# The vector of biases on ACT's queue, and conv1's weights ahead of conv2's: a graph layer on eight cores

## The chip, the cores and the metric

The kernel runs on all 8 cores of one Trainium2 chip. Each core takes 4 of 32 graphs, and the cores do not talk to each other. A core has five engines: PE (TensorE, matrix products; its weight loads are listed as PEld), DVE (VectorE), ACT (ScalarE), POOL (GpSimd) and SP (SyncE, which here only issues transfers). SP and ACT each have a hardware queue for transfers, GpSimd a software one; all three feed the same 16 DMA engines of the core. The metric is the device time in microseconds (us) of the slowest core, lower is better.

## The reference

The input x has 32 graphs of 256 nodes with 128 features, the mask adj is 256 x 256 for each graph. What is computed:

```python
h = relu(layernorm(x))                     # over the 128 features
# the layer, on h:
c  = relu(bn1(conv1(h)))                   # conv1: 128x128, one tap
xc = relu(bn2(conv2(c)) + h)               # conv2: 17 taps along the nodes
s  = h @ w_se.T + b_se                     # 3 values per node
A  = exp(-|s_n - s_m|^2) * adj
x_nmp = A @ relu(h @ w_msg.T + b_msg)
gi = concat(xc, x_nmp) @ w_ih.T + b_ih ;  gh = h @ w_hh.T + b_hh
r, z = sigmoid(gi_r + gh_r), sigmoid(gi_z + gh_z)
n = tanh(gi_n + r * gh_n)
out = x + (1 - z) * n + z * h
```

The biases and the eight vectors of the two batch norms, 16 columns of 128 values in all, are what the kernel calls `vcol`.

## The kernel before, in words

A core holds 1024 tokens (4 graphs of 256 nodes) as 8 tiles of 128 tokens. There is no scheduler: each engine has a program of its own, written by hand in the order in which it runs (`@block.sync`, `gpsimd`, `scalar`, `vector`, `tensor`), and engines meet only at semaphores. An instruction that waits holds up everything behind it on its engine.

**Loads.** SP issues two of the four x groups (L212), then conv2's weights `w2_raw` (17 taps, 1088 KB, L213), conv1's `w1_sb` (64 KB, L214), the gates' `wg_raw`, the mask and x by channels. ACT issues the other two x groups (L356) and the message weights `wm_sb` (L357). GpSimd issues `vcol` (8 KB, 128 rows of 16 values, L234) ahead of its first memset. The profile leaves digits out of names, so `w_raw<-w` is `w2_raw` and `w_sb<-w` is `w1_sb`.

**Start, up to conv1.** DVE takes statistics of x groups 0 and 1 (L516), then waits for `vcol` (L640) and computes `tmp_c`, the variance plus epsilon of the batch norms (L641). Behind it in DVE's program stand the moments, the statistics of groups 2 and 3, and the normalization (L539). POOL waits for `vcol` too, builds `bias_diag`, a diagonal of the message bias (L250, L251), and then the reciprocal roots (L256, L260). PE warms up with 14 matmuls of ones (L879), then adds the message bias to PSUM (L781), which needs `bias_diag`, transposes x (L765) and runs conv1 (L770), which needs `w1_sb`. ACT evacuates h (L372) and conv1's output (L379).

**Sums of taps.** conv2 is done by a scheme of differences over the nodes that needs 20 sums of taps beside the 17 taps. They are formed when `w2_raw` has landed: POOL L264 and L265, DVE L668 and, from both, L670. DVE then rounds a third of the gate weights (L673), splits h (L546) and forms the first differences of conv1's output (L552). Every operand of the large products is split into a rounded part (`_hi`) and its remainder (`_lo`), and a product is three matmuls (L755).

**After.** POOL builds the distance features from L290 on, DVE transposes them at L700, and distances, affinities, aggregation, conv2 and the gates follow, up to the stores of the three pieces of the output.

Of the kernel before, what the change touches and what calls it, by code (L numbers as in the profile page):

```python
# [54 lines left out]
def gnn_layer(nc, x_tok, x_chan, mask_t, vec_col, w1, w2, wg, wm, out):  # L55
# [3 lines left out]
    with ctx:  # L59
        def sb(name, shape, dt=f32):  # L60
            return ctx.enter_context(nc.sbuf_tensor(name, shape, dt))

        def sem(name):
            return ctx.enter_context(nc.semaphore(name))


        vcol = sb("vcol", [P, NVEC])
        w1_sb, wm_sb = sb("w1_sb", [P, P]), sb("wm_sb", [P, MSGW])
# [60 lines left out]
        s_vec, s_w1, s_wm, s_w2, s_wg, s_mask, s_res = (  # L129
            sem(n) for n in ("s_vec", "s_w1", "s_wm", "s_w2", "s_wg", "s_mask", "s_res"))  # L130
# [35 lines left out]
        def group_tiles(g):  # L166
            return slice(g * GROUP, (g + 1) * GROUP)
# [40 lines left out]
        @block.sync  # L208
        def _(sp):
            for g in (0, 2):  # L210
                at = group_tiles(g)
                sp.dma_start(xt[:, at], x_tok[:, at]).then_inc(s_x[g], 16)  # L212
            sp.dma_start(w2_raw[:, 0:TAPS], w2).then_inc(s_w2, 16)  # L213
            sp.dma_start(w1_sb[:], w1).then_inc(s_w1, 16)  # L214
            sp.dma_start(wg_raw[:], wg).then_inc(s_wg, 16)
            sp.dma_start(mask[:], mask_t).then_inc(s_mask, 16)
            sp.dma_start(res[:], x_chan).then_inc(s_res, 16)

            for q, at in enumerate(PIECES[:-1]):
                sp.wait_ge(y_done, q + 1)  # L220
                sp.dma_start(out[:, at], final[:, at]).then_inc(s_out[q], 16)
            for q in range(len(PIECES)):
                sp.wait_ge(s_out[q], 16)

        @block.gpsimd
        def _(pool):
            links = [0]

            def link(ins):
                links[0] += 1  # L230
                ins.then_inc(pool_chain, 1)
                pool.wait_ge(pool_chain, links[0])

            pool.dma_start(vcol[:], vec_col).then_inc(s_vec, 16)  # L234

            link(pool.memset(ident[:], 0.0))
            pool.affine_select(out=ident[:], in_=ident[:], compare_op=ALU.not_equal, fill=1.0, base=0,
# [115 lines left out]
        def _(act):  # L353
            for g in (1, 3):
                at = group_tiles(g)
                act.dma_start(xt[:, at], x_tok[:, at]).then_inc(s_x[g], 16)  # L356
            act.dma_start(wm_sb[:], wm).then_inc(s_wm, 16)  # L357
            def norm_last():

                act.wait_ge(mean_done, 1)  # L360
                last_tiles = range(TILES - GROUP, TILES)
                for q, t in enumerate(last_tiles):
                    act.activation(xt[:, t], xt[:, t], ACT.Identity, bias=minus_mean[:, q]).then_inc(ctr_done, 1)  # L363
                act.wait_ge(rstd_done, 2)
                for q, t in enumerate(last_tiles):
                    act.wait_ge(ctr_done, q + 1)
                    act.activation(xt[:, t], xt[:, t], ACT.Copy, scale=rstd[:, t]).then_inc(xa_done, 1)
# [611 lines left out]
```

## Time and profile before

| | |
|---|---|
| time, median of 3 runs | 72.75 us (72.68 to 72.98) |
| span of the profiled execution, slowest core | 71.3 us |
| median less that span | 1.45 us |
| spans of the 8 cores | 67.0 to 71.3 us |
| busy, of 71.3 us | DVE 54.1, PE 47.8, POOL 45.4, ACT 31.1 us |
| DMA | 4.52 MB, 1909 packets |

The profiled execution is not one of the three timed ones by name: its span runs from the first to the last instruction of the slowest core, and the 1.45 us between it and the median stand for what lies around. A profile row gives an instruction group with its line, its operands and, in brackets, how long its engine had idled before it and for whom. The chain that ended last is followed backward from the last instruction, at each step to what released it. Times in the timelines are from the start of a core's span.

### The profile page before, as it was taken

The page shows a single profiled execution, that of the slowest core. Times are in us where ns is not written, and L with a number is a line of the kernel's source. Part 1 is how long each engine was busy: PE and PEld are TensorE (multiplying, and loading weights), DVE is VectorE, ACT ScalarE, POOL GpSimd, SP SyncE. Part 2 cuts the span into 40 slices and gives each one's busy share as a digit, 9 for nine tenths or more (in the row PEclk, how much of TensorE's full clock was granted, in tenths as well). Part 3 has the DMA queues.
Part 4 walks back from the last instruction along what each step waited for, and adds up shares of the span by engine and source line. Part 5 has one row for each costly group of instructions (what it writes and reads, how often), then busy time and mean ns, then how long its engine had stood idle before and what let it go on. Part 6 is the DMA issues. An engine that isn't in the chain of part 4 may idle for free.

```text
span 71.3 us, 844 instructions; the slowest of 8 cores (67.0 to 71.3 us)
## 1 busy us (share of the span) xinstructions
PE 47.8 (67%) x278; PEld 41.6 (58%) x278; DVE 54.1 (76%) x87; ACT 31.1 (44%) x57; POOL 45.4 (64%) x56
## 2 busy tenths in 40 slices
PE   4940079999953819999089997006299999998000
PEld 4930045858823719999078995005299987996000
DVE  1030288998999999359999999999999633489860
ACT  0700015469739959749153921800009037192500
POOL 4700198926998999999719999999300000869900
PEclk9999755589999999999999999997555899999995
DMA  0959989972000000000000000000000000000214
GB/s 2 242 65 310 292 266 336 322 276 99 2 0 0 0 5 9 0 0 0 0 0 5 0 0 0 0 0 0 0 0 0 9 0 0 5 0 0 102 51 141
DMA packets 1909, 4.52 MB, mean 63 GB/s; under 512 B 224, under 2 KB 1264, under 8 KB 1648
## 3 DMA queue, kind: packets, MB, share of 16 engines
q1 hardware_dynamic: 1296, 4.00, 18.3%
q10 hardware_dynamic: 576, 0.46, 2.2%
q0 software_dynamic: 32, 0.01, 0.5%
q8 instruction: 2, 0.03, 0.2%
q14 instruction: 3, 0.02, 0.1%
HBM read 3.94 MB, written 0.52 MB: 63 GB/s over the span
## 4 chain that ended last, share of the span: by engine, by line
DVE 28%; PE 27%; issue 13%; POOL 11%; DMA 10%; ACT 6%; DVEq 1%; POOLq 0%
PE bank L755 19%; DMA vcol<-vec_col 10%; PE bank L781 5%; DVE quart_dif L556 5%; DVE xc L573 4%; DVE aff_lo L600 4%; DVE factor L705 2%; DVE quart_lo L567 2%; PE bank L765 2%; DVE half_dif L552 2%; DVE w_lo L691 2%; DVE xc L588 2%; POOL sq L295 2%; ACT h_hi L375 1%; ACT w_hi L443 1%
## 5 line engine op out<-in xcount | busy, mean ns | idle before, releaser
L755 PE MATMUL bank<-quart_hi,w_hi 128*128 128x256 f32 x40 | 11.8, 294 | 3.7 <-DVE quart_lo L562 2.0
L755 PE MATMUL bank<-quart_hi,w_lo 128*128 128x256 f32 x40 | 11.4, 285 | 0.0
L755 PE MATMUL bank<-quart_lo,w_hi 128*128 128x256 f32 x40 | 11.4, 285 | 0.0
L755 PEld LDWEIGHTS bank<-quart_hi,w_hi 128*128 128x128 f32 x40 | 7.5, 188 | 4.7 <-DVE quart_lo L562 2.4
L346 POOL TENSOR_TENSOR quart_dif<-w_raw,quart_dif 128x256 f32<-128x256 f32 (+1 forms) x3 | 3.1, 1035 | 10.8 <-ACT w_raw L435 10.8
L755 PEld LDWEIGHTS bank<-quart_lo,w_hi 128*128 128x128 f32 x40 | 7.6, 189 | 0.0
L755 PEld LDWEIGHTS bank<-quart_hi,w_lo 128*128 128x128 f32 x40 | 7.5, 188 | 0.0
L781 PE MATMUL bank<-bias_diag,ones 128*128 128x396 f32 (+1 forms) x6 | 4.1, 821 | 4.9 <-POOL bias_diag L251 4.9
L755 PE MATMUL bank<-aff_hi,msg_hi 128*128 128x256 f32 x8 | 3.0, 378 | 6.1 <-DVE aff_lo L600 6.1
L272 POOL TENSOR_TENSOR w_lo<-w_raw,w_hi 128x512 fp32r<-128x512 f32 (+1 forms) x4 | 6.8, 1702 | 0.3 <-ACT w_hi L443 0.3
L321 POOL TENSOR_TENSOR mask<-aff,mask 128x512 f32<-128x512 f32 x3 | 4.9, 1642 | 2.0 <-ACT aff L409 2.0
L755 PEld LDWEIGHTS bank<-aff_hi,msg_hi 128*128 128x128 f32 x8 | 2.0, 254 | 6.6 <-issue 6.6
L600 DVE TENSOR_TENSOR aff_lo<-mask,aff_hi 128x512 fp32r<-128x512 f32 x4 | 5.7, 1449 | 0.0
L443 ACT ACTIVATE w_hi<-w_raw 128x1024 fp32r<-128x1024 f32 (+2 forms) x6 | 5.2, 861 | 0.0
L781 PEld LDWEIGHTS bank<-bias_diag,ones 128*128 128x128 f32 x6 | 1.7, 329 | 5.9 <-POOL bias_diag L251 5.2
L423 ACT ACTIVATE xc_hi<-xc 128x512 fp32r<-128x512 f32 x2 | 1.2, 632 | 7.4 <-DVE xc L588 7.4
L613 DVE SCALAR_TENSOR_TENSOR w_raw<-w_raw,ghn 128x256 f32<-128x256 f32 (+1 forms) x3 | 2.8, 935 | 2.0 <-ACT w_raw L429 2.0
L879 PE MATMUL bank<-ones 128*128 128x128 f32 x14 | 3.4, 432 | 1.0 <-DVE ones L635 1.0
L363 ACT ACTIVATE xt<-xt,minus_mean 128x128 f32<-128x128 f32 x2 | 0.7, 394 | 7.1 <-DVE minus_mean L533 7.1
L879 PEld LDWEIGHTS bank<-ones 128*128 128x128 f32 x14 | 3.1, 330 | 1.0 <-DVE ones L635 1.0
L250 POOL TENSOR_SCALAR bias_diag<-ident,vcol 128x128 f32<-128x128 f32 x1 | 0.4, 378 | 5.2 <-DMA vcol<-vec_col 5.2
L409 ACT ACTIVATE aff<-bank 128x512 f32<-128x512 f32 x4 | 2.2, 597 | 3.4 <-PE bank L799 3.4
(129 smaller groups left out, 171.5 us busy)
## 6 DMA issues: line engine op xcount, KB each, us to landing
w_raw<-w SPq DMA_DIRECT2D x1, 1088.0 KB, 10.5
mask<-mask_t SPq DMA_DIRECT2D x1, 1024.0 KB, 14.2
wg_raw<-wg SPq DMA_DIRECT2D x1, 576.0 KB, 12.2
res<-x_chan SPq DMA_DIRECT2D x1, 512.0 KB, 13.0
xt<-x_tok SPq DMA_DIRECT2D x2, 128.0 KB, 3.7
xt<-x_tok ACTq DMA_DIRECT2D x2, 128.0 KB, 3.9
out<-xt SPq DMA_DIRECT2D x1, 256.0 KB, 2.0
out<-xt SPq DMA_DIRECT2D x1, 128.0 KB, 2.0
```

The lines of the kernel that those rows point to most:

```text
L272: pool.tensor_tensor(w2_lo[:, at], w2_raw[:, at], w2_hi[:, at].bitcast(f32), ALU.subtract)\
L321: pool.tensor_tensor(mask[:, b], aff[:, b], mask[:, b], ALU.mult).then_inc(aff_done[b], 1)
L346: pool.tensor_tensor(half_h[:, at], tz[:, at], half_h[:, at], ALU.mult).then_inc(zh_done, 1)
L409: act.activation(aff[:, b], bank[B_DIST[b]][:], ACT.Exp).then_inc(exp_done, 1)
L443: act.activation(w2_hi[:, at], w2_raw[:, at], ACT.Copy).then_inc(w2_hi_done, 1)
L556: dve.tensor_tensor(quart_dif[:, c], evens(*half_seq(c), QROW), twice(odds(*half_seq(c), QROW)), ALU.subtract).then_inc(qd_done, 1)
L573: dve.tensor_tensor(phases(xc[:], c), two(p_sum), phases(h[:], c), ALU.add).then_inc(xs_done, 1)
L600: dve.tensor_tensor(aff_lo[:, b], mask[:, b], aff_hi[:, b].bitcast(f32), ALU.subtract).then_inc(afl_done, 1)
L613: dve.scalar_tensor_tensor(tr[:, at], tr[:, at], 1.0, ghn[:, at], ALU.add, ALU.mult).then_inc(rg_done, 1)
L755: last = pe.matmul(out_, w, x, start=first and q == 0, stop=last_ and q == len(pairs) - 1)
L781: pe.matmul(o, ones[:], bias_diag[:].unsqueeze(1).to_broadcast([P, nt, MSGW]), start=True, stop=False)
L879: pe.matmul(bank[B_WARM][:, 0:P], ones[:], ones[:], start=True, stop=True)
```

## The change

Three edits. The issue of `vcol` moves from the head of GpSimd's program to ACT's queue, behind the two x groups and ahead of the message weights. On SP conv1's weights are issued before conv2's. No wait and no operand changes, so the computation is the same.

```diff
             for g in (0, 2):
                 at = group_tiles(g)
                 sp.dma_start(xt[:, at], x_tok[:, at]).then_inc(s_x[g], 16)
+            sp.dma_start(w1_sb[:], w1).then_inc(s_w1, 16)
             sp.dma_start(w2_raw[:, 0:TAPS], w2).then_inc(s_w2, 16)
-            sp.dma_start(w1_sb[:], w1).then_inc(s_w1, 16)
             sp.dma_start(wg_raw[:], wg).then_inc(s_wg, 16)
...
-            pool.dma_start(vcol[:], vec_col).then_inc(s_vec, 16)
...
             for g in (1, 3):
                 at = group_tiles(g)
                 act.dma_start(xt[:, at], x_tok[:, at]).then_inc(s_x[g], 16)
+            act.dma_start(vcol[:], vec_col).then_inc(s_vec, 16)
             act.dma_start(wm_sb[:], wm).then_inc(s_wm, 16)
```

On SP, at the start of its program, this stood before and stands now (`w_raw` is conv2's, `w_sb` conv1's weights):

```order
 L208 UNCONDITIONAL_BRANCH
 L212 DMA xt<-x_tok 128x256 x2
-L213 DMA w_raw<-w 128x2176
-L214 DMA w_sb<-w 128x128
+L213 DMA w_sb<-w 128x128
+L214 DMA w_raw<-w 128x2176
 L215 DMA wg_raw<-wg 128x1152
 L216 DMA mask<-mask_t 128x2048
```

The two loads have changed places; what is behind them has not moved.

On ACT, at the start of its program, before:

```order
L352 UNCONDITIONAL_BRANCH
L356 DMA xt<-x_tok 128x256 x2
L357 DMA wm_sb<-wm 128x132
L363 ACT_TABLE_LOAD
L363 ACTIVATE xt<-xt,minus_mean 128x128 x2
```

and now, with line numbers two lower up to the new line and one lower from there on:

```order
L350 UNCONDITIONAL_BRANCH
L354 DMA xt<-x_tok 128x256 x2
L355 DMA vcol<-vec_col 128x16
L356 DMA wm_sb<-wm 128x132
L362 ACT_TABLE_LOAD
L362 ACTIVATE xt<-xt,minus_mean 128x128 x2
```

The vector's load is third in the queue, and the message weights and the table load stand one place later. On GpSimd the row of the load is gone and nothing else is different; on PE and DVE nothing moves.

## Rows read from the trace of the kernel before

**Rows 1.** The page's chain that ended last, by line, slowest core (3), share of span.

```profile
PE bank L755 19%; DMA vcol<-vec_col 10%; PE bank L781 5%; DVE quart_dif L556 5%; DVE xc L573 4%; DVE aff_lo L600 4%; DVE factor L705 2%; DVE quart_lo L567 2%; PE bank L765 2%; DVE half_dif L552 2%; DVE w_lo L691 2%; DVE xc L588 2%; POOL sq 
```

**Rows 2.** Spans and mean granted clocks of three cores.

```profile
core 0: 68.5 us, clock 0.882
...
core 3: 71.3 us, clock 0.892
...
core 7: 71.3 us, clock 0.886
```

**Rows 3.** Timeline, core 3, DMA issues: start us, us, queue, line.

```profile
1.22 0.74 POOL L234 DMA_DIRECT2D vcol<-vec_col  x1 [0.79 <-POOLq L972]
1.64 0.42 SPq L213 DMA_DIRECT2D w_raw<-w  x1
1.65 0.45 ACTq L357 DMA_DIRECT2D wm_sb<-wm  x1
```

**Rows 4.** Timeline, core 3: start us, us, engine, line, operation, [idle before <-releaser].

```profile
8.48 0.17 DVE L641 TENSOR_SCALAR tmp_c<-vcol 128x2 f32<-128x2 f32 x1 [4.21 <-DMA vcol<-vec_col]
...
10.47 0.69 ACT L363 ACTIVATE xt<-xt,minus_mean 128x128 f32<-128x128 f32 x2 [7.05 <-DVE minus_mean L533]
...
12.24 1.32 POOL L264 TENSOR_TENSOR w_raw<-w_raw 128x512 f32<-128x512 f32 x1 [0.28 <-DMA w_raw<-w]
...
17.31 1.27 DVE L552 TENSOR_TENSOR half_dif<-c 128x548 f32<-128x548 f32 x1 [0.19 <-ACT c L379]
```

**Rows 5.** Timeline, core 7.

```profile
8.86 0.17 DVE L641 TENSOR_SCALAR tmp_c<-vcol 128x2 f32<-128x2 f32 x1 [4.24 <-DMA vcol<-vec_col]
...
12.67 1.27 POOL L264 TENSOR_TENSOR w_raw<-w_raw 128x512 f32<-128x512 f32 x1 [0.33 <-DMA w_raw<-w]
...
17.43 1.53 DVE L552 TENSOR_TENSOR half_dif<-c 128x548 f32<-128x548 f32 x1
...
31.70 0.71 DVE L700 STREAM_TRANSPOSE feat_t<-feat 128x512 f32<-128x512 f32 x1 [2.26 <-POOL feat L308]
```

**Rows 6.** Timeline, core 0.

```profile
5.30 0.17 DVE L641 TENSOR_SCALAR tmp_c<-vcol 128x2 f32<-128x2 f32 x1
...
10.49 1.77 POOL L264 TENSOR_TENSOR w_raw<-w_raw 128x512 f32<-128x512 f32 x1 [1.72 <-DMA w_raw<-w]
...
11.40 1.99 PE L770 MATMUL bank<-h,w_sb 128*128 128x512 f32 x4 [1.14 <-DMA w_sb<-w]
...
14.84 1.52 DVE L552 TENSOR_TENSOR half_dif<-c 128x548 f32<-128x548 f32 x1
...
28.93 0.71 DVE L700 STREAM_TRANSPOSE feat_t<-feat 128x512 f32<-128x512 f32 x1 [2.09 <-POOL feat L308]
```

**Rows 7.** DMA issues, core 3: KB each, median us from issue to landing.

```profile
w_raw<-w SPq DMA_DIRECT2D x1, 1088.0 KB, 10.5
...
wm_sb<-wm ACTq DMA_DIRECT2D x1, 66.0 KB, 10.7
w_sb<-w SPq DMA_DIRECT2D x1, 64.0 KB, 10.5
vcol<-vec_col POOLq DMA_DIRECT2D x1, 8.0 KB, 7.2
```

**Rows 8.** Landing of the four x transfers, core 3, then core 7.

```profile
DMA to landing us min/median/max: 2.6/3.8/5.0
...
DMA to landing us min/median/max: 3.0/3.3/3.7
```

**Rows 9.** DMA queues between 7 and 8 us, core 3: packets, MB, share.

```profile
q1 hardware_dynamic: 36, 0.31, 103.1%
q10 hardware_dynamic: 29, 0.02, 7.6%
```

**Rows 10.** DMA packets, core 0: 3.8 to 4.6 us, then 4.6 to 5.2 us.

```profile
DMA packets 72, 0.20 MB, mean 248 GB/s; under 512 B 18, under 2 KB 53, under 8 KB 53
...
DMA packets 33, 0.18 MB, mean 298 GB/s; under 512 B 4, under 2 KB 13, under 8 KB 13
```

## The prediction

> **What bounds the kernel now.** I read the page's chain first. It starts with one transfer: the wait for the vector of biases holds 10% of the span of the slowest core, the third largest entry of the chain [rows 1]. Then the spans of the cores: 71.3 us on cores 3 and 7, 68.5 us on core 0 [rows 2]. The reader should ask what core 0 did not have to wait for. The timelines tell. GpSimd issues the vector at 1.22 us [rows 3] and it lands 7.2 us later [rows 7]; DVE reaches L641 at 8.48 us on core 3 after 4.21 us of idling, at 8.86 us on core 7, but at 5.30 us on core 0 [rows 4 to 6]. Everything in normalization stands behind L641.
>
> The second gate is the load of conv2's weights. POOL's L264 begins when they have landed: 12.24, 12.67 and 10.49 us on cores 3, 7 and 0 [rows 4 to 6]. The next question is which gate closes last. I take L552, the first difference over conv1's output, as the meter. On core 0, where the vector is early, L552 comes at 14.84, that is 4.35 us after L264 [rows 6]; on core 3 it comes at 17.31, 5.07 after L264 and 8.83 after L641 [rows 4]. So core 0 was held by the weights, core 3 by the vector, and if core 3 had been held by the weights alone it would have had L552 at 12.24 + 4.35 = 16.59, only 0.72 us sooner. For core 7 it is 12.67 + 4.35 = 17.02 against 17.43, or 0.41 us [rows 5]. After L552 little differs: 68.5 - 14.84 = 53.7 us on core 0, 71.3 - 17.31 = 54.0 on core 3, 71.3 - 17.43 = 53.9 on core 7 [rows 2, 4 to 6]. The most that an early vector can bring is therefore some tenths, not the 4.21 us of the wait.
>
> The profiled execution spans 71.3 us; the median of the three timed runs is 72.75, so 1.45 us lie around the span, and I add them to every sum.
>
> **The change, part by part.** *GpSimd's issue goes.* It took 0.74 us on POOL [rows 3]. POOL then idles until the vector lands, so this saves nothing by itself.
>
> *ACT issues one DMA more.* One costs 0.45 us [rows 3]. It moves the message weights' issue and the table load behind it by that much. ACT's first activation comes at 10.47 us after 7.05 us of idling [rows 4], which hides it. Were that cover gone, it would cost 0.45.
>
> *When the vector lands.* The trace does not show this transfer on ACT's queue, so I bound it. From below: not before the x transfer ahead of it, which lands 5.0 us after an issue at about 1.2 us on core 3, at 6.2 us, and 3.7 us after on core 7, at 4.9 us [rows 8]. From above: what stands in that place of the queue now, issued at 1.65 us, is the message weights, and they take 10.7 us, to 12.35 [rows 3, 7]. Both have 128 rows; the vector's are only shorter. Why do 66 KB take as long as the 1088 KB of conv2's weights, 10.5 us [rows 7]? Because the two queues take turns row by row: between 7 and 8 us SP's queue moved 36 packets of 0.31 MB and ACT's 29 of 0.02 MB [rows 9]. A short row waits for a long one each time. So what counts is how many of the vector's 8 rows per engine (128 over 16 engines) and its completion meet rows of conv2's weights. After the change conv1's weights, 8 short rows per engine, stand ahead in SP's queue. If both queues stood level, they would pair off with the vector's. They don't: on core 0 SP had started 19 + 20 = 39 long packets by 5.2 us (72 - 53 and 33 - 13) when ACT had started 9 of the message weights' (13 - 4), a lead of 30 packets, about 2 per engine [rows 10]. So I count 2 turns at the long price. A turn on the slowest engine is, estimated from x's landing to that of the weights, (12.2 - 6.2) / 8 = 0.75 us on core 3 and (12.6 - 4.9) / 8 = 0.96 us on core 7 [rows 4, 5, 8]. With 0.3 us for the short turns (an estimate) the vector lands at 6.2 + 0.3 + 1.5 = 8.0 us on core 3, 0.45 us sooner than now, and at 4.9 + 0.3 + 1.9 = 7.1 on core 7, 1.7 sooner.
>
> The Trainium skill (DMA: Bandwidth & Descriptors, Queues, rings and completion order) says that an engine changes between queues at packet boundaries and drains a packet of some 9 to 17 descriptors from one before it turns to the other. By that the vector would need one turn, not eight. The rows speak for turns of a single row, 36 against 29; what the rule would make of the time is the second rival's.
>
> *Conv2's weights come later.* 64 KB are now ahead of them in their queue, and the vector's rows beside them. Now conv1's weights are issued one slot, some 0.4 us, after conv2's and both take 10.5 us [rows 3, 7]: they cost about 0.4 us of the queue. By bytes alone it would be 72 KB at the 0.33 MB per us of the queues [rows 9], 0.2 us. I take 0.4 and keep 0.1 to 0.9 as ends. It moves L264, and all that stands on it.
>
> *Conv1's weights come several us sooner.* On core 0 conv1 waited 1.14 us for them [rows 6], but its matmuls were done by 13.4 us and DVE came to L552 only at 14.84, held by the tap sums that conv2's weights gate. Nothing gained, on this account or from an earlier message product.
>
> *The sum.* Core 3: the vector's branch gives 17.31 - 0.45 = 16.86, the weights' branch 12.24 + 0.4 + 4.35 = 16.99; the later one is 0.3 sooner than now, 71.0 us. Core 7: 17.43 - 1.7 = 15.7 against 12.67 + 0.4 + 4.35 = 17.42, no change, 71.3. Core 0: 0.4 later, 68.9. The slowest core stays at 71.2 us, and with 1.45 that is 72.6 us.
>
> **The rivals.** *Slower: the vector's rows take turns with the long ones.* Should SP's queue lead by more than 2 rows, each further turn costs 0.75 to 0.96 us on the slowest engine. The vector's branch overtakes the weights' on core 3 from the third turn on. With 4 turns the vector lands at 9.5 us on core 3, 1.0 later than now: 73.7 us. With all 8 it lands with conv2's weights as the message weights do now, 12.35 instead of 8.46: 3.9 later, 76.6 us. For it: the message weights, in the same place of the same queue, do just that today [rows 7]. Against it: the short rows that now stand ahead in SP's queue. The decisive point is the lead of SP's queue at the vector's last row. Chance 0.28, mostly the milder form.
>
> *Faster: the vector lands on x's heels and the weights are hardly delayed.* Then it is there at 5 to 6.5 us and only the weights gate. Core 0 shows the shortest way from L264 to L700, the transpose of the distance features: 28.93 - 10.49 = 18.44 us [rows 6]; on core 7 it is 31.70 - 12.67 = 19.03 [rows 5]. With a delay of 0.1 us core 7 gains 0.5, and the time is 72.2 us; at best, with none, 72.1. The packet rule of the Trainium skill (DMA: Bandwidth & Descriptors) would bring the vector in this way. For it: on core 0 it lands at 5.3 even now. Chance 0.32, as landings vary between executions too, and a shorter idle stretch of PE may spare it a spell at half clock.
>
> *The change of queue does nothing.* Then vector and weights land as now and the time stays 72.75; I count it with the forecast, at 0.40 together, with a range of its own of 72.4 to 73.0.
>
> **How the numbers follow.** Forecast 72.6 us. A measurement of this kernel can tell about 0.5% (0.36 us) from no change. The range reaches from the fast rival with a little more, 71.8, to the slow one with 4 turns, 73.8; the full form of the slow rival and a larger gain are left out. Faster by over 0.5%: 0.32; within: 0.40; slower: 0.28.
>
> **What would show it.** In the profile after: the vector's time to landing, issued at about 1.65 us: 5.5 to 6.5 us for the forecast, 3.5 to 4.5 for the fast rival, 8 to 11 for the slow one. L641 against x's landing says the same. Conv2's weights issued at 2.1 should land about 0.4 later than now, and the gap from L264 to L552 should fall to about 4.4 us on the slow cores; POOL's L264 rather than the vector should head the chain. The forecast is wrong if the vector lands after 9 us on any core, if the weights land no later, or if what follows L552 changes by more than half a us.

## The result

The changed kernel takes 73.85 us in the median of four runs, against 72.8 for the kernel before. The ratio is 1.015 with a 95% interval of 1.010 to 1.020: slower by about 1.0 us. The forecast was 72.6, its range ended at 73.8. In some executions a part of the cores runs longer than in the rest; medians here are over all executions, ratios leave such executions out, and no ratio is given where too few are left. The profile of the changed kernel, spans of the cores (core, us from first to last instruction, granted clock):

```profile
core 0: 70.9 us, clock 0.887
...
core 3: 71.5 us, clock 0.888
...
core 5: 72.0 us, clock 0.867
...
core 7: 71.9 us, clock 0.839
```

The slowest core is now core 5, at 72.0 us; before it was 71.3 [rows 2]. That execution took 73.81 us, so 1.8 us lie around the span. The profile page's chain of the kernel after, by line, and below it the first steps of the chain in order of time (start us, us, what), core 5:

```profile
PE bank L754 18%; DMA vcol<-vec_col 11%; DVE xt L538 5%; DVE xc L572 4%; DVE aff_lo L599 4%; POOL w_lo L270 4%; POOL w_raw L267 2%; DVE quart_lo L566 2%; DVE factor L704 2%; POOL wg_lo L266 2%; DVE xc L587 2%; DVE w_lo L690 2%; POOL sq_a L2
...
1.65 7.79 DMA vcol<-vec_col
...
9.62 0.38 POOL bias_diag L248
...
10.93 0.99 POOL rstd L258
...
12.62 2.95 DVE xt L538 x4
...
17.44 1.51 POOL wg_lo L266
```

The vector's transfer still heads the chain, with 11% in place of 10% [rows 1]. It is issued by ACT at 1.65 and takes 7.8 us; GpSimd's took 7.2 on core 3 [rows 7]. The wait of DVE for it is in the timelines, core 5 and then core 3 (start us, us, engine, line, operation, idle before it and for whom). The lines answer to [rows 4 to 6]; L640, L262 and L551 are what L641, L264 and L552 were:

```profile
9.46 0.17 DVE L640 TENSOR_SCALAR tmp_c<-vcol 128x2 f32<-128x2 f32 x1 [4.83 <-DMA vcol<-vec_col]
...
12.86 1.40 POOL L262 TENSOR_TENSOR w_raw<-w_raw 128x512 f32<-128x512 f32 x1
...
18.55 0.99 DVE L551 TENSOR_TENSOR half_dif<-c 128x548 f32<-128x548 f32 x1 [0.46 <-ACT c L378]
...
5.50 0.17 DVE L640 TENSOR_SCALAR tmp_c<-vcol 128x2 f32<-128x2 f32 x1 [1.10 <-DMA vcol<-vec_col]
...
12.58 1.78 POOL L262 TENSOR_TENSOR w_raw<-w_raw 128x512 f32<-128x512 f32 x1 [3.62 <-DMA w_raw<-w]
...
16.93 1.52 DVE L551 TENSOR_TENSOR half_dif<-c 128x548 f32<-128x548 f32 x1
```

Here both outcomes stand side by side. On core 3 the vector is there at 5.5 us and conv2's weights gate: POOL waits 3.62 us for them, and L551 follows by 4.35 us. On core 5 the vector comes at 9.46 us, and everything hangs on it: 18.55 - 9.46 = 9.09 us to L551. DMA issues of the two cores (KB each, us from issue to landing), core 5 and then core 3:

```profile
w_raw<-w SPq DMA_DIRECT2D x1, 1088.0 KB, 9.1
...
w_sb<-w SPq DMA_DIRECT2D x1, 64.0 KB, 4.4
vcol<-vec_col ACTq DMA_DIRECT2D x1, 8.0 KB, 7.8
...
w_raw<-w SPq DMA_DIRECT2D x1, 1088.0 KB, 10.4
...
w_sb<-w SPq DMA_DIRECT2D x1, 64.0 KB, 3.7
vcol<-vec_col ACTq DMA_DIRECT2D x1, 8.0 KB, 3.8
```

Conv1's weights and the vector have the same number of rows, stand in the same place of their queues and are issued together. On core 3 they land within 0.2 us of each other. On core 5 the vector is 3.4 us later than the weights. The queues show where it was. DMA packets of core 5 from 5.4 to 8.7 us, by size and by queue (packets, MB, share of 16 engines):

```profile
DMA packets 220, 0.86 MB, mean 262 GB/s; under 512 B 35, under 2 KB 119, under 8 KB 134
...
q1 hardware_dynamic: 110, 0.82, 82.4%
q10 hardware_dynamic: 110, 0.05, 7.1%
```

and of core 3 from 4.5 to 5.7 us:

```profile
DMA packets 10, 0.09 MB, mean 73 GB/s; under 512 B 0, under 2 KB 0, under 8 KB 0
```

On core 5 SP's and ACT's queues moved 110 packets each, one for one. Of the 220, 35 are under 512 B: the vector's last rows of 64 B and completions, which trickle between conv2's rows of 8.5 KB; most of ACT's others are rows of the message weights, 528 B each. The starts in the trace show the order: of the 84 rows of 528 B that ACT's queue moved in this window, 70 are followed by the start of a row of conv2's weights 25 ns later (to within 2.5 ns), where 8 to 10 are at other distances between 65 and 175 ns. So a turn is one row. On core 3 no row of the vector was left after 4.5 us.

A transfer has landed when its last engine is done, and the trace has one completion for each of the 16. On core 3 fifteen of the vector's completions came by 5.0 us and the last at 5.5. On core 5 eleven came by 5.9 us and the others at 7.0, 7.1, 7.1, 7.8 and 9.4; on core 7 thirteen by 5.7 and the others at 7.7, 8.1 and 9.7. The vector is late on a few engines only, and the slowest sets the time.

Over the eight cores, from every core's landings in the two profiled executions (us from the span's start, lowest, mean, highest):

| | before | after |
|---|---|---|
| last x group | 4.9, 5.3, 6.2 | 4.5, 5.0, 5.6 |
| vector of biases | 5.3, 7.2, 8.8 | 5.4, 7.5, 9.7 |
| conv1's weights | 11.0, 11.7, 13.0 | 5.3, 6.0, 7.4 |
| conv2's weights | 10.3, 11.2, 12.6 | 10.3, 11.7, 12.5 |
| first half difference (L552, then L551) | 14.8, 16.1, 17.4 | 16.2, 17.3, 18.8 |

### The profile page after: what moved, and what is told of

The parts are those of the page before. It is cut to its first block, busy times and chain, and to the rows that moved or that the text cites. A ratio compares the mean times of both kernels' runs of the same rounds, so it can differ in the third digit from the quotient of the medians.

```text
span 72.0 us, 844 instructions; the slowest of 8 cores (67.3 to 72.0 us)
## 1 busy us (share of the span) xinstructions
PE 49.8 (69%) x278; PEld 43.0 (60%) x278; DVE 53.8 (75%) x87; ACT 31.2 (43%) x57; POOL 45.0 (62%) x55
## 4 chain that ended last, share of the span: by engine, by line
DVE 30%; POOL 21%; PE 18%; issue 13%; DMA 11%; ACTq 1%; DVEq 1%; ACT 1%; POOLq 0%
PE bank L754 18%; DMA vcol<-vec_col 11%; DVE xt L538 5%; DVE xc L572 4%; DVE aff_lo L599 4%; POOL w_lo L270 4%; POOL w_raw L267 2%; DVE quart_lo L566 2%; DVE factor L704 2%; POOL wg_lo L266 2%; DVE xc L587 2%; DVE w_lo L690 2%; POOL sq_a L292 2%; DVE quart_dif L555 2%; POOL rstd L258 1%
## 5 line engine op out<-in xcount | busy, mean ns | idle before, releaser
L754 PE MATMUL bank<-quart_hi,w_hi 128*128 128x256 f32 x40 | 12.9, 322 | 3.4 <-issue 1.8
L754 PE MATMUL bank<-quart_lo,w_hi 128*128 128x256 f32 x40 | 12.5, 313 | 0.0
L754 PE MATMUL bank<-quart_hi,w_lo 128*128 128x256 f32 x40 | 12.5, 313 | 0.0
L754 PEld LDWEIGHTS bank<-quart_hi,w_hi 128*128 128x128 f32 x40 | 8.7, 217 | 4.4 <-issue 4.2
L344 POOL TENSOR_TENSOR quart_dif<-w_raw,quart_dif 128x256 f32<-128x256 f32 (+1 forms) x3 | 3.1, 1035 | 10.3 <-ACT w_raw L434 10.3
L754 PEld LDWEIGHTS bank<-quart_hi,w_lo 128*128 128x128 f32 x40 | 8.8, 219 | 0.0
L754 PEld LDWEIGHTS bank<-quart_lo,w_hi 128*128 128x128 f32 x40 | 8.7, 217 | 0.0
L270 POOL TENSOR_TENSOR w_lo<-w_raw,w_hi 128x512 fp32r<-128x512 f32 (+1 forms) x4 | 7.7, 1947 | 0.0
L566 DVE TENSOR_TENSOR quart_lo<-quart_dif,quart_hi 128x544 fp32r<-128x544 f32 x3 | 4.3, 1448 | 0.0
L538 DVE TENSOR_SCALAR xt<-xt,moments,rstd 128x128 f32<-128x128 f32 x6 | 3.6, 661 | 0.5 <-POOL rstd L258 0.5
```

Of the source, the lines that this page charges most:

```text
L270: pool.tensor_tensor(w2_lo[:, at], w2_raw[:, at], w2_hi[:, at].bitcast(f32), ALU.subtract)\
L344: pool.tensor_tensor(half_h[:, at], tz[:, at], half_h[:, at], ALU.mult).then_inc(zh_done, 1)
L538: dve.tensor_scalar(xt[:, t], xt[:, t], moments[:, t, 0:1], rstd[:, t], ALU.subtract, ALU.mult)\
L566: dve.tensor_tensor(flat(quart_lo[:, c, 1:3]), flat(quart_dif[:, c]), flat(quart_hi[:, c, 1:3]).bitcast(f32), ALU.subtract).then_inc(ql_do ...
L754: last = pe.matmul(out_, w, x, start=first and q == 0, stop=last_ and q == len(pairs) - 1)
```

## The experiments

The theory is that of the turns: SP's and ACT's queues alternate row by row on each DMA engine, and a short transfer is late where its last rows meet rows of conv2's weights. The first rival is that the swap of the weights costs the time by itself; the second that the vector's last engine is slow on any queue, or that bytes decide.

| kernel | us, median (runs) | before, same chip | ratio, interval | vector lands, lowest to highest |
|---|---|---|---|---|
| vector on ACT, weights not swapped | 77.04 (4), lowest 75.82 | 72.83 | | 10.5 to 11.6 |
| weights swapped only | 72.64 (12) | 72.83 | 0.999, 0.993 to 1.004 | 5.5 to 6.6 |
| vector at the head of ACT's queue | 75.02 (6) | 72.83 | 1.035, 1.029 to 1.040 | 3.4 to 4.3 |
| the same, weights swapped | 72.92 (12) | 72.83 | 1.005, 1.000 to 1.010 | 3.4 to 4.4 |
| changed kernel, more short rows on SP | 72.91 (4) | 72.90 | | 5.8 to 6.8 |
| changed kernel, 8 KB more on ACT | 78.07 (6), lowest 76.80 | 72.90 | | 10.6 to 12.8 |
| vector inside conv1's load | 72.74 (6) | 72.90 | | 5.8 to 6.8 |
| the same, early split of h | 72.56 (6) | 72.90 | | 5.9 to 7.7 |
| vector inside conv1's load, mask later | 72.59 (12) | 72.47 | 1.003, 0.997 to 1.009 | 5.8 to 8.0 |
| changed kernel again | 73.80 (4), lowest 72.66 | 72.47 | | 5.7 to 10.1 |

**One part alone: the vector on ACT's queue.**

```diff
-            pool.dma_start(vcol[:], vec_col).then_inc(s_vec, 16)
+            act.dma_start(vcol[:], vec_col).then_inc(s_vec, 16)   # behind ACT's x groups
```

> The vector is on ACT's queue behind x, but conv1's weights stay behind conv2's, so no short rows stand ahead in SP's queue. Theory of the turns (each row of the vector that meets a row of conv2's weights waits one long turn, 0.75 to 0.96 us on the slowest engine): all 8 rows and the completion meet long rows, the vector lands at 10 to 12.5 us on the slow cores and the time is 75.5 to 77 us. Rival (the loss came from conv1's weights ahead of conv2's, which land 0.46 us later on the mean, and the vector's last engine is slow on any queue): the vector lands as in the changed kernel, 5.5 to 9.7 us, conv2's weights at 11.2 on the mean as before, and the time is 72.6 to 73.0.

The loss is the largest but one of the study: 77.04 us in the median and 75.82 in the lowest run, so at least 3.0 us above the 72.83 of the kernel before. DMA issues and timeline of core 1:

```profile
w_raw<-w SPq DMA_DIRECT2D x1, 1088.0 KB, 8.8
...
vcol<-vec_col ACTq DMA_DIRECT2D x1, 8.0 KB, 9.0
...
10.64 0.17 DVE L640 TENSOR_SCALAR tmp_c<-vcol 128x2 f32<-128x2 f32 x1 [5.48 <-DMA vcol<-vec_col]
...
14.05 1.40 POOL L262 TENSOR_TENSOR w_raw<-w_raw 128x512 f32<-128x512 f32 x1
...
20.10 1.81 DVE L551 TENSOR_TENSOR half_dif<-c 128x548 f32<-128x548 f32 x1
```

8 KB take 9.0 us where 1088 KB take 8.8: the vector lands with conv2's weights, within 0.2 us. Its rows meet long rows: of the 90 rows of 64 B that ACT's queue moved on this core between 5.5 and 8.5 us, 72 are followed by the start of a row of conv2's weights 7 ns later, where 4 to 13 are at distances between 47 and 157 ns. POOL's L262 has no wait in brackets; the weights have long landed and POOL comes 3.41 us after L640. The rival's 72.6 to 73.0 is out.

**The other part alone: the swap.**

```diff
+            sp.dma_start(w1_sb[:], w1).then_inc(s_w1, 16)
             sp.dma_start(w2_raw[:, 0:TAPS], w2).then_inc(s_w2, 16)
-            sp.dma_start(w1_sb[:], w1).then_inc(s_w1, 16)
```

> Only conv1's weights move ahead of conv2's; the vector stays with GpSimd. Theory of the turns: GpSimd's queue carries one data packet and one completion per engine, and these now meet short rows rather than long ones, so the vector lands at 5 to 6.5 us; conv2's weights land 0.4 us later than before; time 72.2 to 72.8. Rival (conv1's weights ahead are the loss): the vector is unchanged at 5.3 to 8.8 us and the time is that of the changed kernel, 73.5 to 74.

No difference that can be measured, at 0.999. The swap is not the loss. GpSimd's vector now lands at 5.5 to 6.6 us on all cores, where it had come at up to 8.8. Timeline of the slowest core, 4:

```profile
5.58 0.17 DVE L641 TENSOR_SCALAR tmp_c<-vcol 128x2 f32<-128x2 f32 x1 [0.52 <-DMA vcol<-vec_col]
...
12.21 1.79 POOL L264 TENSOR_TENSOR w_raw<-w_raw 128x512 f32<-128x512 f32 x1 [3.17 <-DMA w_raw<-w]
...
16.57 1.52 DVE L552 TENSOR_TENSOR half_dif<-c 128x548 f32<-128x548 f32 x1
```

L552 follows L264 by 4.36 us, and on the other seven by 4.29 to 4.35: conv2's weights gate everywhere. DVE idles 0.52 us for the vector in place of up to 4.24 [rows 5], and the time has not moved. Conv2's weights landed at 11.3 us on the mean of this profile, not the expected 0.4 us later than the 11.2 before. The two parts together say that the vector's place on ACT's queue costs at least 3.0 us by itself and about 1.0 us with conv1's weights ahead of conv2's: the swap takes back most of what the other part costs.

**The vector first in ACT's queue, without and with the swap.**

```diff
-            pool.dma_start(vcol[:], vec_col).then_inc(s_vec, 16)
...
+            act.dma_start(vcol[:], vec_col).then_inc(s_vec, 16)
             for g in (1, 3):
                 at = group_tiles(g)
                 act.dma_start(xt[:, at], x_tok[:, at]).then_inc(s_x[g], 16)
```

> The vector is issued by ACT ahead of its two x groups, conv1's weights stay behind conv2's. Theory of the turns: its rows meet only x's 1 KB rows, it lands at 2.5 to 3.5 us on every core; ACT's x groups land 0.2 to 0.4 us later; then conv2's weights alone gate, L552 follows POOL's first tap sum by 4.35 us on every core, and the time is 72.0 to 72.4. Rival (the slowest engine decides whatever the queue): the vector still lands after 5 us on some cores and the time is 72.6 to 73.

> As the kernel with the vector at the head of ACT's queue, but conv1's weights ahead of conv2's. With the vector out of the way this prices the swap by itself. Theory of the turns: conv2's weights land 0.4 us later and the time is that much above the kernel with the vector at the head, 72.4 to 72.8. Rival (the swap is most of the loss): 73.3 to 74.

The first of these was expected to be the best kernel and is 3.5% slower. The vector lands early, as expected, but the last x group does not. Kernel with the vector at the head, core 5: DMA issues, landing of the four x groups, and the wait of DVE:

```profile
w_raw<-w SPq DMA_DIRECT2D x1, 1088.0 KB, 10.5
...
vcol<-vec_col ACTq DMA_DIRECT2D x1, 8.0 KB, 2.7
...
DMA to landing us min/median/max: 2.5/4.2/10.6
...
12.29 0.48 DVE L515 BATCH_NORM_STATS2 stats<-xt 128x6 f32<-128x128 f32 x2 [5.56 <-DMA xt<-x_tok]
```

The last x group takes 10.6 us where it took 5.0 or 3.7 [rows 8]. My expectation priced nine short rows ahead of x at 0.2 to 0.4 us. They cost 7 us on this core, where x had landed 3.8 us after its issue before, and 5 us on the mean of the cores, since they push x's rows out of step: what stands third in ACT's queue meets what stands third in SP's, and that is conv2's weights. With the swap the third in SP's queue is short, x lands at 6.1 to 7.8 us, and 2.1 us of time come back (75.02 to 72.92). The vector is early here and GpSimd issues nothing, so the loss is that of the same turns with another victim. The second kernel was to price the swap with the vector out of the way; as the first one had this loss of its own, it does not.

**Dose and antidote.** In the first kernel SP loads conv1's weights once more into a spare tile, in the second ACT loads the vector once more, each ahead of what matters:

```diff
             sp.dma_start(w1_sb[:], w1).then_inc(s_w1, 16)
+            sp.dma_start(w1_pad[:], w1).then_inc(s_pad, 16)      # first kernel
...
+            act.dma_start(vcol_pad[:], vec_col).then_inc(s_pad, 16)   # second kernel
             act.dma_start(vcol[:], vec_col).then_inc(s_vec, 16)
```

> The changed kernel, and SP loads conv1's weights a second time, into a spare tile, between conv1's and conv2's: nine more short entries per engine ahead of the long rows. Theory of the turns (the vector is late on an engine where its last rows meet long rows of conv2's weights): the vector's rows meet short rows only and it lands at 5 to 6.7 us on all cores, within 0.5 us or so of x's last group; conv2's weights land 0.4 us later again, 11.5 to 12.5; L552 follows POOL's first sum by 4.35 us on every core; time 72.8 to 73.4, below the changed kernel in spite of 64 KB more. Rival (small rows on ACT's queue are slow in themselves, or the extra bytes decide): the vector still lands at 8 to 10 us on some cores and the time is 74 to 74.6.

> The changed kernel, and ACT loads the vector once into a spare tile ahead of the real load: 128 more rows of 64 bytes, 8 KB. Theory of the turns: the real vector's nine entries per engine now pair with conv2's long rows, as in the kernel with the vector alone on ACT's queue, and it lands at 10 to 12 us; time 75.5 to 77.5, for 8 KB. Rival (bytes, or a fixed latency of the queue): 8 KB cost 0.1 to 0.3 us, the vector lands at 6 to 10 us, time 73.8 to 74.2.

Both went the way of the theory. With 64 KB more the vector lands at 5.8 to 6.8 us on all cores, the first half difference follows POOL's first tap sum by 4.33 to 4.35 us on all cores, and the loss of the changed kernel is gone: 72.91 us against 72.90 for the kernel before, by the medians, without an interval. With 8 KB more the time is 78.07 us in the median and 76.80 in the lowest run. Two expectations were off: conv2's weights landed at 10.5 to 12.6 us in the first kernel, not from 11.5 on, and the second kernel's median lies above the expected 77.5. DMA issues of the second kernel, core 3:

```profile
w_raw<-w SPq DMA_DIRECT2D x1, 1088.0 KB, 10.5
...
vcol_pad<-vec_col ACTq DMA_DIRECT2D x1, 8.0 KB, 6.3
vcol<-vec_col ACTq DMA_DIRECT2D x1, 8.0 KB, 10.7
```

Two equal transfers of 8 KB, issued one behind the other: 6.3 us for the first, 10.7 for the second, which lands with conv2's weights again.

**A version without the vector's rows.** The 16 columns are put beside conv1's weights in one load of 128 rows, issued by SP ahead of conv2's:

```diff
+        w1_vec = sb("w1_vec", [P, P + NVEC])
+        w1_sb, vcol = w1_vec[:, 0:P], w1_vec[:, P:P + NVEC]
...
+            sp.dma_start(w1_vec[:], w1).then_inc(s_w1, 16)
             sp.dma_start(w2_raw[:, 0:TAPS], w2).then_inc(s_w2, 16)
```

> The vector's 16 columns stand beside conv1's weights in one load of 128 rows of 576 bytes, issued by SP right behind x, ahead of conv2's weights; GpSimd and ACT load no vector. Theory of the turns: no row is added to any queue, so nothing is pushed against the long rows; the vector lands with conv1's weights at 5 to 7 us, the message weights start beside conv2's as before, L552 follows POOL's first sum by 4.35 us, and the time is that of the kernel with only the swap, 72.2 to 72.8. Rival (the vector must leave the hardware queues): 73 or more.

> As the kernel with the vector inside conv1's load, and DVE splits the first half of h (0.68 us) while it waits for POOL's first tap sum, between L668 and L670, rather than after L673. Expected: L552 follows POOL's first sum by 3.6 to 3.9 us in place of 4.35; POOL's own row of work is nearly without gaps up to the distance features (0.3 us idle), so of the 0.6 us only 0.2 to 0.4 arrive at the end: 71.9 to 72.5 us, 0.3 below the kernel without it. Rival (the split contends with POOL's sum, and the chain through POOL decides): no difference between the two.

The first is at 72.74 us as expected, within the spread of the kernel before (71.09 to 73.76 us). In the second `norm_split(0)` stands between L668 and L670, and it did nothing for L552; the time, 72.56 us, cannot be told from the first one's. Its timeline, core 0:

```profile
10.31 1.77 POOL L262 TENSOR_TENSOR w_raw<-w_raw 128x512 f32<-128x512 f32 x1 [0.89 <-DMA w_raw<-w]
...
12.71 1.15 DVE L544 TENSOR_TENSOR h_lo<-h,h_hi 128x512 fp32r<-128x512 f32 x1 [1.75 <-ACT h_hi L373]
...
13.78 0.68 DVE L669 TENSOR_TENSOR w_raw<-w_raw 128x512 f32<-128x512 f32 x1
...
14.65 0.72 DVE L550 TENSOR_TENSOR half_dif<-c 128x548 f32<-128x548 f32 x1
```

The split waits 1.75 us for the rounded half of h, which ACT makes only after both halves of h, and starts at 12.71 us, when the sum that it was to run beside is over. It then holds L669 back to 13.78. L550 follows L262 by 4.34 us, as without it. The expected 0.6 us were counted as a gap of DVE without asking whether the operand is there in it.

**Does the mask slow the last engine?**

```diff
+            sp.wait_ge(s_w2, 16)
             sp.dma_start(mask[:], mask_t).then_inc(s_mask, 16)
```

> As the kernel with the vector inside conv1's load, and SP issues the mask and x by channels only when conv2's weights have landed, so that engines which finish early do not take bandwidth from the ones that are behind. Now conv2's weights gate L552 on every core by 4.35 us. If rows of the mask slow the last engine, the weights land 0.3 to 1 us sooner (10.8 on the mean of the cores without the wait) and the time is 71.9 to 72.4. Rival (the last engine is slow by itself, or the other core's traffic slows it): the weights land at 10.5 to 11 as without the wait, the mask lands 2 to 3 us later, which nobody waits for, and the time is 72.5 to 73.

No such effect is seen. Conv2's weights land at 11.0 us on the mean of the cores, against 10.8 without the wait, in one profile each, and the time is that of the kernel before (1.003). The mask landed only 1.2 us later on the mean (17.3 against 16.1), less than the expected 2 to 3. L551 followed the first sum by 4.35 us on five cores only; on the three others it took 4.6, 4.9 and 6.1, two of them being the cores with the latest conv1 load (8.0 and 7.7 us).

**The changed kernel once more.**

> The changed kernel once more, beside the one above on one chip. Theory of the turns: on some cores, not always the same, the vector lands 3 to 5 us behind x's last group, on others within 1 us, and the time is 73.6 to 74.2. Rival (the first measurement was an accident of its executions): 72.6 to 73.2, and the vector within 2 us of x everywhere.

The median is 73.8 us again, but the four runs lie at 72.66, 73.59, 74.01 and 75.25 us, and the lowest, the profiled one, is within the spread of the kernel before on that chip (71.81 to 73.44). So this measurement does not confirm the 1.5% by itself. The profiled execution is instructive. The spans of two cores, then core 3's vector and its way to L551:

```profile
core 3: 70.5 us, clock 0.911
...
core 7: 70.8 us, clock 0.873
...
vcol<-vec_col ACTq DMA_DIRECT2D x1, 8.0 KB, 8.5
...
10.13 0.17 DVE L640 TENSOR_SCALAR tmp_c<-vcol 128x2 f32<-128x2 f32 x1 [5.87 <-DMA vcol<-vec_col]
...
19.59 1.80 DVE L551 TENSOR_TENSOR half_dif<-c 128x548 f32<-128x548 f32 x1
```

Core 3 has the latest vector of all profiles of this kernel, 10.1 us, and L551 at 19.59, 2.2 us later than any core before the change. Yet it ends at 70.5 us, because what follows L551 took only 50.9 us there. On four other cores the vector landed below 6 us. So a late vector on one core need not show in the time; how often it does not is not settled by four runs.

## Why the prediction was wrong

*What bounds the kernel* held in part: two gates, the vector and conv2's weights, and little to gain behind the second. With the swap alone, or with the vector inside conv1's load, the vector lands at 5.5 to 6.8 us, L552 follows L264 by 4.29 to 4.36 us on 14 of 16 cores (4.43 and 4.67 on the others), and no gain in time could be measured. But the step that turned this into time, *after L552 little differs*, was read from three cores (53.7 to 54.0 us) and failed: the same profile has 51.8 us on core 6 and 54.3 on core 1, and all profiles 50.5 to 55.5. With the vector inside conv1's load the latest L552 comes at 15.9 us in place of 17.4, and the span is 71.0 us in place of 71.3; what was won before L552 was lost behind it (see the last section). Two slips change nothing: the vector's 10% is the second entry of the chain, not the third [rows 1], and core 7's own sum of 71.3 us gives 72.75 us with the 1.45, not 72.6.

*The queues' turns* held too, and the row-by-row reading of [rows 9] with it: 110 packets against 110 above, and the starts of single rows one behind the other. The Trainium skill (DMA: Bandwidth & Descriptors, Queues, rings and completion order) speaks of packets of several descriptors as the unit of the turn; here the unit was a single row, and the measurement decides.

*The step that failed is the number of long turns.* I took a lead of 2 rows from the mean over 16 engines of core 0 [rows 10] and multiplied it by the turn of the slowest engine. The vector has landed when the last engine is done, so that engine's lead and its turns both count. The completions show it: half of the engines of cores 5 and 7 had their part of the vector by 5.1 us, sooner than the 7.1 and 8.0 of the forecast, and the last had it at 9.4 and 9.7. How many turns that was is an estimate. On core 5 conv1's weights landed at 6.0 us and conv2's at 11.2, about 0.65 us a row over 8 rows; the vector was 3.4 us behind conv1's weights, that is 5 turns. On core 7 it is (11.8 - 7.4) / 8 = 0.55 us and 9.7 - 7.4 = 2.3 us, 4 turns. Both assume that one engine was last in all three, which the profile does not say. On cores 3, 4 and 6 the vector landed within 0.3 us of conv1's weights, so it was none. Predicted were landings of 8.0 us on core 3 and 7.1 on core 7; core 3 had 5.5, core 7 had 9.7 and core 5 9.4. Why one engine leads by more than the others, and on which core, no run shows. The measured time is that of the slower rival in the form with 4 turns, for which the vector at 9.5 us and 73.7 us were worked out, at a chance of 0.28 for all its forms. That it meets the time to 0.2 us is in part luck: it had the late vector on core 3 and 1.45 us around the span. With the mean lead replaced by the worst it would have stood first.

*The vector's branch was priced a little too low.* I carried 8.83 us from L641 to L552; it was 9.09 us on core 5, and 9.46 on core 1 of the kernel with the vector alone on ACT's queue. In that kernel, and on core 5, POOL's tap sums wait for nothing but POOL itself. Part of the difference is seen in DVE's normalization, before on core 3 and after on core 5:

```profile
11.58 2.06 DVE L539 TENSOR_SCALAR xt<-xt,moments,rstd 128x128 f32<-128x128 f32 x4
...
12.54 3.03 DVE L538 TENSOR_SCALAR xt<-xt,moments,rstd 128x128 f32<-128x128 f32 x4
```

The same four instructions take 1.0 us longer, and ACT's evacuation of the second half of h comes 6.75 us after L640 in place of 6.49 us after L641, which is the 0.26 us. POOL's first tap sum began 0.66 us into them before and 0.32 us into them after; that this lengthens them was not tested.

*Conv2's weights* came 0.5 us later on the mean (11.2 to 11.7), where 0.4 was taken; in single profiles of the swap alone it is 0.0, and 0.6 with the vector at the head, so the size is uncertain. It matters only where they gate.

*What lies around the span* is 1.8 us (1.7 to 1.9) in every execution whose time and span are both known (73.81 and 72.0, 72.64 and 70.8, 72.76 and 71.0), not 1.45. The execution profiled before was thus not the median one: its 71.3 us stand for some 73.1, an estimate. With 18.55 + 53.4 + 1.8 core 5 gives 73.8 us.

*Issue on ACT, issue on GpSimd, early conv1 weights* were costed at nothing. The swap alone shows this for the last, together with what it does to conv2's weights; the other two were not tried by themselves.

## What to carry to other kernels

Here a short transfer did not travel by its bytes but by its rows: on a queue that alternates with another, each row waits for one row of the other's transfer, so ask for each load what stands in the same place of the other queue, and keep a small load that all wait for in step with small ones or inside one of them. Where a landing is the last of many engines, a mean lead is no estimate of it; take the worst core's landing of the nearest such transfer. And look for the gate that closes second before paying for the first: with the vector early, no gain in time could be measured here.

## What the runs showed beside

How much follows L552 is less fixed than the three cores before showed: 50.5 to 55.5 us over all profiles. It goes with the place of a spell at a lower granted clock: on the 30 of the 96 profiled cores whose clock was full from 18 to 5 us before their end, what follows L552 took 50.5 to 52.9 us, 51.5 on the mean; on the other 66 it took 52.0 to 55.5, 53.9 on the mean. Two cores of the second measurement of the changed kernel, PE's busy time and granted clock by stretch (us; PE, PEld, DVE, ACT, POOL busy with counts, PEclk, DMA share, GB/s), core 3 and then core 0:

```profile
46.00:50.00 4.00, 4.00 (x29) 4.00 (x28) 4.00 (x4) 1.85 (x4) 4.00 (x2) 0.78 0.00 0
...
53.00:69.00 16.00, 10.32 (x68) 9.14 (x67) 12.14 (x17) 5.98 (x12) 7.90 (x7) 0.98 0.07 24
...
46.00:50.00 4.00, 2.11 (x9) 1.88 (x10) 4.00 (x3) 0.00 (x0) 2.67 (x1) 0.59 0.00 0
50.00:58.00 8.00, 8.00 (x43) 7.41 (x43) 5.28 (x10) 3.10 (x6) 0.00 (x0) 0.78 0.01 2
58.00:69.00 11.00, 5.52 (x42) 5.08 (x40) 7.33 (x12) 3.87 (x8) 6.16 (x6) 0.92 0.14 48
```

On core 0 the granted clock is below full in all three stretches, while the last products run (0.59, 0.78, 0.92 of 2.4 GHz, a mix of its two levels); on core 3 the spell is over by 50 us (1.00 from 50 to 53 us), and from 53 us on the clock is 0.98. With L551 4.4 us later than on core 0 (19.59 against 15.19), core 3 ended only 1.2 us later. PE was busy all through 46 to 50 us on core 3 and for 2.11 of the 4 us on core 0. That the spell's place comes from how late PE's work falls was not tested, and it may be why the kernels with the earliest L552 do not end earlier: the one with the vector inside conv1's load has it at 15.2 us on the mean, 0.8 sooner than before, and what follows takes 54.5 us on the mean of its cores, against 53.7 before.
